# Moving the distance products of a pair behind the state sums at a pair's end

## The chip, the cores and the metric

The kernel runs on one core of a Trainium2 chip. The metric is the device time of one execution in microseconds, and lower is better. Three runs of the kernel before took 1349.14 to 1351.54 us, with a median of 1350.76 us. The profiled execution took 1350.77 us, so its own time and the median stand for each other; its span, from the first to the last instruction, is 1349.0 us.

## The reference, cut to what matters

The program is one decoder block over 16 batches of 256 tokens with 256 features: a selective state-space layer, an alignment of each batch against a context by dynamic time warping, and a mixture of 64 experts. Only the first and the start of the second are touched here.

```python
delta = softplus(x @ W_delta @ W_dt + b_dt)            # [b, l, d]
dA  = exp(delta[..., None] * A)                        # 16 states n for each feature d
dBx = delta[..., None] * Bm[:, :, None, :] * x[..., None]
def step(h, inp):                                      # over the 256 tokens
    dA_t, dBx_t, C_t = inp
    h = dA_t * h + dBx_t
    return h, einsum('bdn,bn->bd', h, C_t)
x = x + y + D * xn                                     # y: sum over the 16 states
# then, per batch, with small = ctx and large = layernorm(x):
D = sqrt(max(|a|^2 + |b|^2 - 2 a.b, 0))                # 256 x 256 distances
R = dtw(D); backtrack; gather and scatter-add
```

## The kernel before, in words

Two batches make a pair, and there are eight pairs, p = 0 to 7. The function `states` handles one pair in 16 slots, one for each state n. Features lie on the 128 partitions in two chunks, and the 512 tokens of a pair lie along the free dimension. Every engine has its own instruction stream, written by hand as one loop over the slots (`for p, n in slots`), and it executes what that loop emits in that order. Engines are held together by semaphores alone.

In slot n of pair p the engines do this for the recurrence:

- GpSimd multiplies the input by B for a state (`times_b`, L408).
- ScalarE computes the decay of the *next* slot's state, exp(delta * A), in two activations (`decay`, L682), one for each chunk, into the two PSUM banks st_da. There is one such bank for a chunk, so a half of the decay can be written only when VectorE's scan of the state before has read that half. It then copies C of the next slot to PSUM (`take_c`, L689).
- VectorE scans the next slot's state along the tokens (`scans`, L517, one scan for each chunk), and multiplies this slot's result by C (`times_c`, L525, into st_hc).
- TensorE adds that product to the running sum y in PSUM, turned to tokens on partitions (`total`, L940). At n = 0 it first opens the sum with D * xn (L934), which needs the sum of the pair before to have been read out.

At slot 0 of the next pair VectorE adds y to x (`add_y`, L531), once `total` of slot 15 is done; in its stream this stands behind `times_c` of slot 0. In slot 1 it takes the statistics of the new x (`mean_d`, L536 and L540).

Beside the recurrence the slots carry two other jobs. The pair p + 1 is prepared: among others ScalarE normalizes it (`normalize`, L634, in slots 1 and 2), TensorE turns it (`turn_x`, L847, slot 3) and ScalarE takes it from PSUM (`take_xt`, L643, slot 4). For the pair p - 1, whose state sum is done, the distances are made: its tokens and its context are turned, and at the end TensorE forms the distance products of each of its two batches. `products(p, 0)` and `products(p, 1)` (L918, L880, L922) write the PSUM banks st_w1 and st_w0. ScalarE takes each half with a Relu into st_dd (`take_d`, L754 and L752), and SyncE stores st_dd to memory in slot 5 of the pair after.

In the stream of TensorE `products(p - 1, 0)` stands ahead of `total` in slot 14, and `products(p - 1, 1)` ahead of `total` in slot 15. In the stream of ScalarE `take_d` of half 0 stands at the end of slot 15 and `take_d` of half 1 at the end of slot 0 of the next pair, both behind `decay` and `take_c` of their slot. Pairs 1 to 6 end in this way; in the last pair the products come after the loop.

Of the kernel before, what the change touches and what calls it, by code (L numbers as in the profile page):

```python
# [165 lines left out]
def states(K):  # L166
# [6 lines left out]
    with ExitStack() as c:  # L173
# [89 lines left out]
        real = lambda p: 0 <= p < NP  # L263
# [338 lines left out]
        def _(act):  # L602
# [82 lines left out]
            def take_c(k):  # L685
                act.wait_ge(c_in[k % CRING], k // CRING * 16 + 16)
                if k >= 2:
                    act.wait_ge(hc_ok, k - 1)
                nc.scalar.activation(c_ps[k % 2][:, :], c_sb[k % CRING], ACT.Copy).then_inc(c_ok, 1)  # L689
# [14 lines left out]
            def rough_scale_d(p):  # L704
                u = p % 2
                act.wait_ge(mean_d_ok, p + 1)
                nc.scalar.activation(log_d[u][:, :], mv_d[u][:, :, 1], ACT.Ln, bias=eps[:, :]).then_inc(logs_d, 1)
                act.wait_ge(logs_d, p + 1)
                nc.scalar.activation(rough_d[u][:, :], log_d[u][:, :], ACT.Exp, scale=-0.5).then_inc(rough_d_ok, 1)
# [30 lines left out]
            def take_d(p, h):  # L740
                u = p % 2
                act.wait_ge(d_mm, p * 2 + h + 1)
                if h == 0:
                    act.wait_ge(aa_ok, p + 1)
                    if p >= 2:
                        act.wait_ge(stored[0], landed(p - 2, 0))
                        act.wait_ge(stored[1], landed(p - 2, 1))
                for t in range(2 * h, 2 * h + 2):
                    at = slice(t % 2 * L, (t % 2 + 1) * L)
                    row = w_ps[1 - h][:, at]  # L750
                    if t % DIRS == 1:
                        m = nc.scalar.activation(dd[u][:, t, :], row[:, ::-1], ACT.Relu)  # L752
                    else:
                        m = nc.scalar.activation(dd[u][:, t, :], row, ACT.Relu, bias=aa[u][:, t:t + 1])  # L754
                m.then_inc(d_ok, 1)

            for p, n in slots:
                k = p * N + n
                if (p, n) == (-1, 15):
                    act.wait_ge(a_ok, 1)  # L760
                    decay(0)
                    take_c(0)
                if real(p) and k + 1 < NP * N:
                    decay(k + 1)
                    take_c(k + 1)
                a, d = real(p + 1), real(p - 1)
                if n == 0:
                    if real(p - 2):
                        take_d(p - 2, 1)
                if n == 1 and a:  # L770
                    normalize(p + 1, 0)
                if n == 2 and a:
                    normalize(p + 1, 1)
                if n == 3 and d:
                    squares(p - 1, (0, 1))
                if n == 4 and a:
                    take_xt(p + 1, 0)
                    take_xt(p + 1, 1)
                if n == 5 and d:
                    rough_scale_d(p - 1)  # L780
                    squares(p - 1, (2,))
                if n == 6:
                    if a:
                        take_lb(p + 1)
                    if d:
                        take_ct(p - 1, 0)
                        squares(p - 1, (3,))
                if n == 7:
                    if real(p + 2):
                        rough_scale(p + 2)  # L790
                    if d:
                        normalize_d(p - 1, (0, 1))
                if n == 8:
                    if a:
                        take_z(p + 1, 0)
                    if d:
                        normalize_d(p - 1, (2,))
                if n == 9:
                    if a:
                        take_z(p + 1, 1)  # L800
                    if d:
                        normalize_d(p - 1, (3,))
                if n == 10:
                    if a:
                        exp_z(p + 1)
                        log_z(p + 1)
                if n == 11:
                    if d:
                        take_st(p - 1, 0)
                if n == 12 and d:  # L810
                    take_st(p - 1, 1)
                    square_st(p - 1)
                if n == 13:
                    if d:
                        take_ct(p - 1, 1)
                    if p == LASTP:
                        squares(p, (0, 1))
                if n == 14 and p == LASTP:
                    squares(p, (2, 3))
                if n == 15 and d:  # L820
                    take_d(p - 1, 0)
            p = LASTP
            rough_scale_d(p)
            normalize_d(p, (0, 1))
            take_d(p - 1, 1)
# [9 lines left out]
        def _(pe):  # L835
# [72 lines left out]
            def products(p, h):  # L908
                pe.wait_ge(st_ok, p * 2 + 2)
                if h == 0:  # L910
                    pe.wait_ge(ct_ok, p * 2 + 2)
                    pe.wait_ge(sq2_ok, p + 1)
                    pe.wait_ge(aa_ok, p + 1)
                of_batch = slice(h * L, (h + 1) * L)
                for t in range(2 * h, 2 * h + 2):
                    at = slice(t % 2 * L, (t % 2 + 1) * L)
                    for c_ in range(DC):
                        nc.tensor.matmul(w_ps[1 - h][:, at], ct_sb[:, c_, t * P:(t + 1) * P], st_sb[:, c_, of_batch],  # L918
                                         start=(c_ == 0), stop=False)
                    if t % DIRS:  # L920
                        squares_mirrored(w_ps[1 - h][:, at], p, t, False)
                    m = nc.tensor.matmul(w_ps[1 - h][:, at], ones[:, :], sq2[:, of_batch], start=False, stop=True)  # L922
                m.then_inc(d_mm, 1)

            def total(k):
                p, n = divmod(k, N)
                if n == 0:
                    if p == 0:
                        pe.wait_ge(diag_ok, DC)
                    else:  # L930
                        pe.wait_ge(x_ok, p * 2)
                    for t in range(PTT):
                        for dh in range(DC):
                            nc.tensor.matmul(y_ps[t // 2][:, t % 2, dh * P:(dh + 1) * P],  # L934
                                             xt[p % 2][:, dh, t * P:(t + 1) * P], diag[:, dh, :],
                                             start=(t % 2 == 0 and dh == 0), stop=False)
                pe.wait_ge(hc_ok, k + 1)
                for t in range(PTT):
                    for dh in range(DC):
                        m = nc.tensor.matmul(y_ps[t // 2][:, t % 2, dh * P:(dh + 1) * P],  # L940
                                             hc_sb[k % RING][:, dh, t * P:(t + 1) * P], K.ident[:, :], start=False,
                                             stop=(n == N - 1 and t % 2 == 1 and dh == DC - 1))
                m.then_inc(summed, 1)

            for p, n in slots:
                a, d = real(p + 1), real(p - 1)
                if n == 3 and a:
                    turn_x(p + 1, 0)
                    turn_x(p + 1, 1)
                if n == 5:  # L950
                    if a:
                        low_rank(p + 1)
                    if d:
                        turn_ctx(p - 1, 0)
                if n == 7 and a:
                    steps(p + 1, 0)
                    steps(p + 1, 1)
                if n == 10 and d:
                    turn_s(p - 1, 0)
                if n == 11 and d:  # L960
                    turn_s(p - 1, 1)
                if n == 12 and d:
                    turn_ctx(p - 1, 1)
                if n >= 14 and p == LASTP:
                    total(p * N + n)
                    continue
                if n == 14 and d:
                    products(p - 1, 0)
                if n == 15 and d:
                    products(p - 1, 1)  # L970
                if real(p):
                    total(p * N + n)

            p = LASTP
            products(p - 1, 0)
# [1377 lines left out]
```

## Time and profile before

| what | value |
|---|---|
| runs, median (lowest to highest) | 1350.76 us (1349.14 to 1351.54) |
| profiled execution: time, span | 1350.77 us, 1349.0 us |
| mean granted TensorE clock | 0.865 |
| busy: PE, DVE, ACT, POOL | 974.3, 910.1, 560.9, 659.4 us |
| the stage `states` on VectorE | up to about 540 us of the span |

PE is the row of matmuls, PEld that of weight loads, DVE is VectorE, ACT ScalarE, POOL GpSimd. The shares are averages over stages with different limits, so the stage of the change is read by itself. In rows in order of time, the first number is the start and the second the time from the first start to the last end of the instructions that the row merges; "x16" is how many there are. The trace records each of these 32-bit matmuls as two, so one `total` of 8 matmuls is "x16". An interval in brackets at the end is the time for which the engine stood idle before the row, and behind the arrow is what ended it. The start of the next row on an engine can lie about 0.1 us ahead of the end of the one before.

### The profile page before, as it was taken

The numbers are of one execution on the slowest core, as the hardware profiler recorded it, in microseconds if no ns is written. First come the engines' busy times: TensorE is split into PE (matmuls) and PEld (weight loads), VectorE is DVE, ScalarE is ACT, GpSimd is POOL, SyncE is SP. The second block draws the span as 40 slices with busy tenths as digits, with TensorE's granted clock in tenths as the row PEclk, the third lists the DMA queues.
The fourth block names the chain that finished last, engine by engine and source line by source line (L and its number), as shares of the span: only waits on it lengthen the run. The fifth ranks groups of instructions, "written<-read, shape, count | busy, mean of one in ns | idle before, by whom it ended". The sixth has DMA issues, their size and how long they took to land. (4 is left out here: it accounts for less than half of the span.)

```text
span 1349.0 us, 20322 instructions
## 1 busy us (share of the span) xinstructions
PE 974.3 (72%) x6561; PEld 892.1 (66%) x6561; DVE 910.1 (67%) x2069; ACT 560.9 (42%) x1247; POOL 659.4 (49%) x599
## 2 busy tenths in 40 slices
PE   3667877787878768477400587299999999999940
PEld 1556766676767667466400476199999999999940
DVE  2999999999999996688798687223333333333318
ACT  3667686868777764344100364012212122222200
POOL 5987868778787861100100077444343444544420
PEclk8899999999999999555555798599999999999985
DMA  7544465565556551122204011298888989989729
GB/s 220 182 130 153 148 174 160 143 182 149 172 150 185 162 168 42 25 42 53 65 0 125 21 51 56 56 331 266 272 271 281 290 283 300 299 298 307 268 72 343
DMA packets 163528, 232.58 MB, mean 172 GB/s; under 512 B 34380, under 2 KB 87996, under 8 KB 162656
## 3 DMA queue, kind: packets, MB, share of 16 engines
q1 hardware_dynamic: 145808, 207.79, 50.2%
q0 software_dynamic: 11280, 19.06, 4.3%
q10 hardware_dynamic: 6336, 4.44, 1.0%
q8 instruction: 53, 0.87, 0.3%
q14 instruction: 51, 0.42, 0.1%
HBM read 203.08 MB, written 23.95 MB: 168 GB/s over the span
## 5 line engine op out<-in xcount | busy, mean ns | idle before, releaser
L940 PE MATMUL st_y_ps<-ident,st_hc 128*128 128x128 f32 x2048 | 271.4, 289 | 115.7 <-DVE st_hc L525 115.7
L940 PEld LDWEIGHTS st_y_ps<-ident,st_hc 128*128 128x128 f32 x2048 | 253.5, 201 | 138.4 <-DVE st_hc L525 137.7
L408 POOL TENSOR_TENSOR st_u<-st_dx,codes 128x1024 f32<-128x1024 f32 x128 | 298.9, 2357 | 42.9 <-DVE st_h L517 42.4
L517 DVE TENSOR_TENSOR_SCAN st_h<-st_da,st_u 128x512 f32<-128x512 f32 x256 | 298.5, 1210 | 9.6 <-POOL st_u L408 9.6
L2079 PE MATMUL mo_h<-mo_xt,w 128*128 128x128 f32 (+17 forms) x2048 | 279.7, 288 | 1.9 <-DVE mo_xt L2176 1.9
L2079 PEld LDWEIGHTS mo_h<-mo_xt,w 128*128 128x128 f32 x2048 | 269.4, 192 | 6.3 <-issue 2.5
L2182 DVE TENSOR_TENSOR mo_inter<-mo_silu,mo_h 128x128 f32<-128x128 f32 (+17 forms) x256 | 78.0, 304 | 247.8 <-ACT mo_silu L2153 245.2
L682 ACT ACTIVATE st_da<-st_delta,st_a_neg 128x510 f32<-128x510 f32 x256 | 171.7, 685 | 66.9 <-DVE st_h L517 60.1
L2020 POOL DMA_INDIRECT outs<-mo_o,choice x95 | 93.4, 983 | 206.2 <-DVE mo_o L2193 192.7
L2153 ACT ACTIVATE mo_silu<-mo_h 128x128 f32<-128x128 f32 (+17 forms) x256 | 74.2, 290 | 284.3 <-PE mo_h L2079 284.3
L525 DVE TENSOR_TENSOR st_hc<-st_h,st_cps 128x1024 f32<-128x1024 f32 x128 | 153.5, 1200 | 0.0
L2013 POOL DMA_INDIRECT mo_xg<-xn,table x93 | 90.0, 968 | 34.7 <-issue 28.1
L1210 PE MATMUL wv_e<-wv_r,wv_shift 128*128 128x1 f32 x274 | 75.9, 348 | 40.7 <-DVE wv_r L1148 40.1
L1210 PEld LDWEIGHTS wv_e<-wv_r,wv_shift 128*128 128x128 f32 x274 | 68.5, 312 | 48.4 <-issue 46.4
L689 ACT ACTIVATE st_cps<-codes 128x512 f32<-128x512 f32 x128 | 76.7, 599 | 39.4 <-DVE st_hc L525 38.7
L2093 PE MATMUL mo_ot_ps<-mo_inter,wo 128*128 128x190 f32 (+16 forms) x512 | 84.7, 299 | 0.0
L1525 POOL DMA_INDIRECT bucket<-ex_row,ex_slot x64 | 62.1, 970 | 40.4 <-DVE ex_slot L1695 21.2
L2085 PE MATMUL mo_o_ps<-wo,mo_inter 128*128 128x256 f32 x256 | 73.9, 392 | 0.0
L2093 PEld LDWEIGHTS mo_ot_ps<-mo_inter,wo 128*128 128x128 f32 x512 | 73.6, 190 | 0.0
L1200 ACT ACTIVATE wv_r<-wv_e,wv_edge_big 128x1 f32<-128x1 f32 x137 | 35.8, 261 | 64.6 <-PE wv_e L1210 64.6
L1812 ACT ACTIVATE ex_apart<-ex_col,ex_mid 128x256 f32<-128x256 f32 x32 | 14.3, 498 | 94.9 <-DVE ex_mid L1590 94.9
L1277 POOL MEMSET tb_shift<- 128x128 f32 x1 | 0.2, 205 | 109.0 <-POOLq L1037 109.0
(329 smaller groups left out, 1356.0 us busy)
## 6 DMA issues: line engine op xcount, KB each, us to landing
codes<-bc SPq DMA_DIRECT2D x256, 256.0 KB, 3.7
w<-in_L_ffn_w_dram SPq DMA_DIRECT2D x128, 512.0 KB, 5.3
wo<-in_L_ffn_wo_dram SPq DMA_DIRECT2D x64, 512.0 KB, 7.2
co_got<-outs SPq DMA_DIRECT2D x16, 512.0 KB, 6.2
wave<-dist SPq DMA_DIRECT2D x16, 274.0 KB
x<-in_x_dram SPq DMA_DIRECT2D x8, 512.0 KB, 8.8
st_cx<-in_ctx_dram SPq DMA_DIRECT2D x8, 512.0 KB, 4.2
dist<-st_dd SPq DMA_DIRECT2D x32, 128.0 KB, 2.9
```

The lines of the kernel that those rows point to most:

```text
L408: nc.gpsimd.tensor_tensor(u_sb[k % URING][:, :, :], dx[p % 2][:, :, :], over_chunks(b_sb[k % BRING]), ALU.mult).then_inc(u_ok, 1)
L517: nc.vector.tensor_tensor_scan(h_sb[k % HRING][:, dh, :], da_ps[dh][:, :], u_sb[k % URING][:, dh, :], 0.0, ALU.mult, ALU.add).then_inc(h_o ...
L525: nc.vector.tensor_tensor(hc_sb[k % RING][:, :, :], h_sb[k % HRING][:, :, :], over_chunks(c_ps[k % 2][:, :]), ALU.mult).then_inc(hc_ok, 1)
L682: nc.scalar.activation(by_batch(da_ps[dh][:, :]), by_batch(delta[p % 2][:, dh, :]), ACT.Exp, scale=a_neg[:, dh, n:n + 1]).then_inc(da_ok, 1)
L689: nc.scalar.activation(c_ps[k % 2][:, :], c_sb[k % CRING], ACT.Copy).then_inc(c_ok, 1)
L940: m = nc.tensor.matmul(y_ps[t // 2][:, t % 2, dh * P:(dh + 1) * P], hc_sb[k % RING][:, dh, t * P:(t + 1) * P], K.ident[:, :], start=False, ...
L1210: nc.tensor.matmul(e_ps[t % 4][:, 0:1], K.shift[:, :], r[:, t + 1, SW:SW + 1], start=True, stop=True).then_inc(e_mm, 1)
L2013: nc.gpsimd.indirect_dma_start(xg[k % XR][0:n, a, :], None, K.xn_dram[:, :], bass.IndirectOffsetOnAxis(ap=K.table[0:n, at:at + 1], axis=0) ...
L2020: nc.gpsimd.indirect_dma_start(K.outs_dram[:, :], bass.IndirectOffsetOnAxis(ap=K.choice[0:n, at:at + 1], axis=0), o_sb[k % XR][0:n, a, :], ...
L2079: ins = nc.tensor.matmul(h_ps[m][:, i, 0:n], K.w[r][i][:, c_, m * P:(m + 1) * P], xt[u][:, c_, 0:n], start=(c_ == 0), stop=(c_ == DC - 1))
L2093: ins = nc.tensor.matmul(ot_ps[:, c_, 0:n], K.w[r][2][:, m, c_ * P:(c_ + 1) * P], inter[m][:, 0:n], start=(m == 0 and c_ == 0), stop=(m == ...
L2182: nc.vector.tensor_tensor(inter[m][:, 0:n], silu[m][:, 0:n], h_ps[m][:, 1, 0:n], ALU.mult).then_inc(inter_ok, 1)
```

## The change

The instructions stay the same. `products` of half 0 moves from ahead of `total` of slot 14 to behind `total` of slot 15; `products` of half 1 moves from ahead of `total` of slot 15 to behind `total` of slot 0 of the next pair. Each `take_d` moves one slot later in ScalarE's stream.

```diff
@@ ScalarE, loop over the slots
                 a, d = real(p + 1), real(p - 1)
-                if n == 0:
-                    if real(p - 2):
-                        take_d(p - 2, 1)
+                if n == 0 and real(p - 2):
+                    take_d(p - 2, 0)
+                if n == 1 and real(p - 2):
+                    take_d(p - 2, 1)
                 if n == 1 and a:
                     normalize(p + 1, 0)
...
-                if n == 15 and d:
-                    take_d(p - 1, 0)
             p = LASTP
+            take_d(p - 1, 0)
             rough_scale_d(p)
@@ TensorE, loop over the slots
-                if n == 14 and d:
-                    products(p - 1, 0)
-                if n == 15 and d:
-                    products(p - 1, 1)
                 if real(p):
                     total(p * N + n)
+                if n == 15 and d:
+                    products(p - 1, 0)
+                if n == 0 and real(p - 2):
+                    products(p - 2, 1)
```

TensorE's stream in the kernel before, from the distance products of half 0 in slot 14 to `total` of slot 15 (L918, L922, L880 and L922 are one half of the products, L940 is `total`):

```order
L918 MATMUL st_w<-st_st,st_ct 128x256 x2
L922 MATMUL st_w<-st_sq,st_ones 128x256
L918 MATMUL st_w<-st_st,st_ct 128x256 x2
L880 MATMUL st_w<-st_aa,st_mirror 128x256
L922 MATMUL st_w<-st_sq,st_ones 128x256
L940 MATMUL st_y_ps<-ident,st_hc 128x128 x8
L918 MATMUL st_w<-st_st,st_ct 128x256 x2
L922 MATMUL st_w<-st_sq,st_ones 128x256
L918 MATMUL st_w<-st_st,st_ct 128x256 x2
L880 MATMUL st_w<-st_aa,st_mirror 128x256
L922 MATMUL st_w<-st_sq,st_ones 128x256
L940 MATMUL st_y_ps<-ident,st_hc 128x128 x8
```

Each half stands ahead of one `total`, which therefore comes after it. The same stream in the changed kernel, directly behind `total` of slot 15 (L934 opens the sum of the next pair):

```order
L918 MATMUL st_w<-st_st,st_ct 128x256 x2
L922 MATMUL st_w<-st_sq,st_ones 128x256
L918 MATMUL st_w<-st_st,st_ct 128x256 x2
L880 MATMUL st_w<-st_aa,st_mirror 128x256
L922 MATMUL st_w<-st_sq,st_ones 128x256
L934 MATMUL st_y_ps<-st_diag,st_xt 128x128 x8
L940 MATMUL st_y_ps<-ident,st_hc 128x128 x8
L918 MATMUL st_w<-st_st,st_ct 128x256 x2
L922 MATMUL st_w<-st_sq,st_ones 128x256
L918 MATMUL st_w<-st_st,st_ct 128x256 x2
L880 MATMUL st_w<-st_aa,st_mirror 128x256
L922 MATMUL st_w<-st_sq,st_ones 128x256
```

Half 1 now stands behind the opening of the next pair's sum and its first `total`, and `total` of slot 1 follows it.

ScalarE's stream in the kernel before, from `take_c` of slot 15 (the first row) to `normalize` in slot 1 (the last row; st_w1 is half 0, st_w0 is half 1, L682 is `decay`):

```order
L689 ACTIVATE st_cps0<-codes 128x512
L754 ACTIVATE st_dd0<-st_w1,st_aa0 128x256
L752 ACTIVATE st_dd0<-st_w1 128x256
L682 ACTIVATE st_da0<-st_delta0,st_a_neg 128x2x255
L682 ACTIVATE st_da1<-st_delta0,st_a_neg 128x2x255
L689 ACTIVATE st_cps1<-codes 128x512
L754 ACTIVATE st_dd0<-st_w0,st_aa0 128x256
L752 ACTIVATE st_dd0<-st_w0 128x256
L682 ACTIVATE st_da0<-st_delta0,st_a_neg 128x2x255
L682 ACTIVATE st_da1<-st_delta0,st_a_neg 128x2x255
L689 ACTIVATE st_cps0<-codes 128x512
L634 ACTIVATE st_xn<-x,st_nmr1,st_rstd1 128x256 x2
```

Half 0 stands ahead of the decay of state 1, and half 1 ahead of the decay of state 2. The same stretch of the changed kernel:

```order
L689 ACTIVATE st_cps0<-codes 128x512
L682 ACTIVATE st_da0<-st_delta0,st_a_neg 128x2x255
L682 ACTIVATE st_da1<-st_delta0,st_a_neg 128x2x255
L689 ACTIVATE st_cps1<-codes 128x512
L754 ACTIVATE st_dd0<-st_w1,st_aa0 128x256
L752 ACTIVATE st_dd0<-st_w1 128x256
L682 ACTIVATE st_da0<-st_delta0,st_a_neg 128x2x255
L682 ACTIVATE st_da1<-st_delta0,st_a_neg 128x2x255
L689 ACTIVATE st_cps0<-codes 128x512
L754 ACTIVATE st_dd0<-st_w0,st_aa0 128x256
L752 ACTIVATE st_dd0<-st_w0 128x256
L634 ACTIVATE st_xn<-x,st_nmr1,st_rstd1 128x256 x2
```

The decay of state 1 now stands ahead of half 0, and the decay of state 2 between the halves; the decay of state 3 follows the last row in both kernels. The streams of VectorE, GpSimd and SyncE are the same in both kernels. The streams differ at the ends of pairs 1 to 6, six places, and nowhere else.

## Rows read from the trace of the kernel before

**Rows 1.** The page's groups: line, engine, operation; busy, mean; idle before, releaser.

```profile
L517 DVE TENSOR_TENSOR_SCAN st_h<-st_da,st_u 128x512 f32<-128x512 f32 x256 | 298.5, 1210 | 9.6 <-POOL st_u L408 9.6
...
L682 ACT ACTIVATE st_da<-st_delta,st_a_neg 128x510 f32<-128x510 f32 x256 | 171.7, 685 | 66.9 <-DVE st_h L517 60.1
```

**Rows 2.** Busy time in the stretch of one pair: length; busy us; TensorE clock; DMA.

```profile
161.00:223.00 62.00, 46.30 (x336) 40.82 (x336) 60.22 (x68) 46.52 (x87) 48.28 (x35) 1.00 0.55 163
```

**Rows 3.** Waits of VectorE to 545 us: total, times, longest.

```profile
DVE x L531 <- PE st_y_ps L940: 12.9, 7, 2.8
```

**Rows 4.** VectorE in order of time, end of pair 2 and start of pair 3.

```profile
154.78 1.20 DVE L525 TENSOR_TENSOR st_hc<-st_h,st_cps 128x1024 f32<-128x1024 f32 x1
155.90 2.34 DVE L517 TENSOR_TENSOR_SCAN st_h<-st_da,st_u 128x512 f32<-128x512 f32 x2
158.15 1.20 DVE L525 TENSOR_TENSOR st_hc<-st_h,st_cps 128x1024 f32<-128x1024 f32 x1
161.03 1.29 DVE L531 TENSOR_TENSOR x<-x,st_y_ps 128x512 f32<-128x512 f32 x2 [1.68 <-PE st_y_ps L940]
162.23 2.33 DVE L517 TENSOR_TENSOR_SCAN st_h<-st_da,st_u 128x512 f32<-128x512 f32 x2
...
167.32 2.30 DVE L517 TENSOR_TENSOR_SCAN st_h<-st_da,st_u 128x512 f32<-128x512 f32 x2
...
177.37 2.34 DVE L517 TENSOR_TENSOR_SCAN st_h<-st_da,st_u 128x512 f32<-128x512 f32 x2
```

**Rows 5.** TensorE in order of time, the same place.

```profile
151.21 1.03 PE L918 MATMUL st_w<-st_st,st_ct 128*128 128x256 f32 x4
...
154.23 1.95 PE L940 MATMUL st_y_ps<-ident,st_hc 128*128 128x128 f32 x16
156.02 1.03 PE L918 MATMUL st_w<-st_st,st_ct 128*128 128x256 f32 x4
...
159.04 1.95 PE L940 MATMUL st_y_ps<-ident,st_hc 128*128 128x128 f32 x16
162.37 2.05 PE L934 MATMUL st_y_ps<-st_diag,st_xt 128*128 128x128 f32 x16 [1.38 <-DVE x L531]
164.26 3.74 PE L940 MATMUL st_y_ps<-ident,st_hc 128*128 128x128 f32 x32
170.79 2.05 PE L940 MATMUL st_y_ps<-ident,st_hc 128*128 128x128 f32 x16 [2.80 <-DVE st_hc L525]
```

**Rows 6.** ScalarE in order of time, the same place.

```profile
159.24 0.47 ACT L754 ACTIVATE st_dd<-st_w,st_aa 128x256 f32<-128x256 f32 x1 [2.36 <-PE st_w L922]
...
159.88 1.30 ACT L682 ACTIVATE st_da<-st_delta,st_a_neg 128x510 f32<-128x510 f32 x2
...
161.62 1.08 ACT L634 ACTIVATE st_xn<-x,st_nmr,st_rstd 128x256 f32<-128x256 f32 x2
...
174.73 1.07 ACT L643 ACTIVATE st_xt<-st_w 128x512 f32<-128x512 f32 x2
175.68 1.39 ACT L682 ACTIVATE st_da<-st_delta,st_a_neg 128x510 f32<-128x510 f32 x2
```

**Rows 7.** VectorE, end of pair 6 and start of pair 7; end of pair 7.

```profile
463.20 1.20 DVE L525 TENSOR_TENSOR st_hc<-st_h,st_cps 128x1024 f32<-128x1024 f32 x1
...
469.44 1.29 DVE L531 TENSOR_TENSOR x<-x,st_y_ps 128x512 f32<-128x512 f32 x2 [1.68 <-PE st_y_ps L940]
...
475.74 2.30 DVE L517 TENSOR_TENSOR_SCAN st_h<-st_da,st_u 128x512 f32<-128x512 f32 x2
...
523.41 1.28 DVE L531 TENSOR_TENSOR x<-x,st_y_ps 128x512 f32<-128x512 f32 x2 [2.80 <-PE st_y_ps L940]
```

**Rows 8.** TensorE's sums elsewhere: after a long wait, after a middling one, and undisturbed.

```profile
41.84 6.13 PE L940 MATMUL st_y_ps<-ident,st_hc 128*128 128x128 f32 x32 [11.80 <-DVE st_hc L525]
...
418.81 3.62 PE L940 MATMUL st_y_ps<-ident,st_hc 128*128 128x128 f32 x16 [2.80 <-DVE st_hc L525]
...
519.53 3.84 PE L940 MATMUL st_y_ps<-ident,st_hc 128*128 128x128 f32 x32 [1.31 <-DVE st_hc L525]
```

## The prediction

> **What bounds the kernel now.** The page's groups show VectorE's scans waiting for GpSimd once at the start and for nothing else [rows 1]. The busy times of one pair say the same for the whole engine: in a pair of 62.00 us VectorE works 60.22 us, while TensorE and ScalarE work about 46 [rows 2]. So in this stage time is lost or won only where VectorE stands idle. The table of waits gives one such place that comes back: `add_y` (L531) waits for TensorE's sum, 12.9 us in 7 waits, the longest 2.8 [rows 3]. In order of time the wait is 1.68 us at the end of pair 2 [rows 4] and again of pair 6 [rows 7]; the longest, 2.80 us at the end of pair 7 [rows 7], is left as it is. So 12.9 - 2.8 = 10.1 us stand at the six changed places.
>
> Why it waits is seen on TensorE [rows 5]. Products of half 0 start at 151.21 and hold the engine 3.02 us (to 154.23), `total` of slot 14 holds it 1.79 (to 156.02), half 1 again 3.02 (to 159.04), and only then comes `total` of slot 15, whose input was ready at 154.78 + 1.20 = 155.98 [rows 4].
>
> The row that matters as much is on ScalarE [rows 6]. At slot 0 its stream waits 2.36 us at `take_d` of half 1 (159.24), and the decay of state 2 starts right behind it, at 159.88. That decay needs the scan of state 1, of 155.90 to 158.24, so its last input was there 1.6 us before it ran: it was held by the instruction ahead of it in the stream. VectorE doesn't show this, since its scan of state 2 (162.23) stood behind the waiting `add_y`. One cover hides the other.
>
> **The change, part by part: the first wait.** I lay the new streams over the end of pair 2.
> - With half 0 and half 1 gone from slots 14 and 15, `total` of slot 15 starts 0.05 us after its input, as L934 does after `add_y` (161.03 + 1.29 = 162.32, start 162.37): 155.98 + 0.05 = 156.03. After a wait 16 records hold TensorE 1.89 us (162.37 to 164.26), so it is free at 157.92 [rows 4, 5].
> - `add_y` then finds its sum and starts when VectorE is free, at 158.15 + 1.11 = 159.26 (a product of this form gives way 1.11 to 1.12 us after its start, 154.78 to 155.90). It ends at 160.55, and VectorE could scan state 2 at 159.26 + 1.20 = 160.46. The wait of 1.68 us is gone [rows 4].
> - Products of half 0 run on TensorE from 157.92 to 160.94. ScalarE's `take_d` starts 0.20 us after TensorE's next row (159.04 against 159.24), at 161.14, and gives way 0.64 us later (159.24 to 159.88), at 161.78. Queued behind it stands the decay of state 2. Its first half takes 0.69 us [rows 1], to 162.47, and VectorE can scan at 162.50. The signal from ScalarE to VectorE is in no row here; I take 0.03 us, and the rows bound it by 0 and the 0.20 that ScalarE waits after TensorE.
> So state 2 is scanned at 162.50 instead of 162.23: the first gain is spent, and 0.27 us more.
>
> **The second wait.** TensorE goes on at 160.94: L934 (needs `add_y`, done at 160.55) 1.79 us, `total` of slot 0 1.79 us, half 1 3.02 us, to 167.54. ScalarE takes half 1 at 167.74 and is free at 168.38. Behind that stands `normalize`, two activations; those take 1.08 us, and two of a like size let the next start 0.95 after (174.73 to 175.68) [rows 6]. I take 1.00 between the two. The decay of state 3 thus starts at 169.38, its first half ends at 170.07, and VectorE scans at 170.10. Before, that scan started at 167.32, and VectorE would be ready for it at 162.50 + 5.09 = 167.59 [rows 4]. The place comes out 170.10 - 167.32 = 2.78 us later than before, after all gains.
>
> From there on the pattern of before returns, shifted. The decay of state 4 needs the scan of state 3 and ScalarE free of the second half of `normalize`; that ends about 172.1, against a scan of state 4 due at 173.46. SyncE stores st_dd in slot 5, behind a load that needs `take_c` of state 3 (about 171), and `take_d` is done by 168.4. GpSimd's squares read nothing that moved. The last pair's end has the same streams in both kernels.
>
> At the sixth place there is no pair left to normalize. The same steps from the row at 463.20 [rows 7]: sum at 464.45, free at 466.34; half 0 to 469.36; 1.79 + 1.79 to 472.94; half 1 to 475.96; ScalarE 476.16 to 476.80; with 0.72 the scan is at 477.52, against 475.74 before: 1.78 us.
>
> **Sum:** 5 x 2.78 + 1.78 = 15.7 us on the profiled 1350.77 us, which is also the median: 1366.5 us. Nothing after this stage is touched, and VectorE has no idle time before pair 7's end that could give any of it back.
>
> **Unknown costs.** The signal is worth 0 to +0.17 us a place, +1.0 in all; `normalize` -0.05 to +0.08, -0.3 to +0.4. TensorE's wait ahead of `total` of slot 2 grows from 2.80 us [rows 5] to about 4.3 (167.54 + 1.79 to 173.59). At 418.81 a sum behind a wait of 2.80 took 3.62 us, close to double [rows 8]. Were `total` of slot 2 and the turning of x behind it (1.04 us undisturbed, an estimate from 1.89 us for 16 like records) both doubled, x would be taken 1.5 to 2 us late; ScalarE is then due 1.0 us before the scan of state 6 needs it (decay's first half ends 175.68 + 0.69 = 176.37, scan 177.37 [rows 4, 6]), so at most some 0.6 to 1.0 us comes through, at five places 0 to +5. I take 0, as the doubled sum at 418.81 is followed by no wait of VectorE [rows 3]. A gain beyond 10.1 us is excluded: VectorE has no more idle time there. The three runs spread 2.4 us.
>
> The Trainium skill has a rule that speaks to this ("TensorE: Matmul & The Clock Gate", section "HAM oscillation — how this bites in real kernels"): matmuls behind a long wait start at the slow clock, and pay for it each time. By it all five sums of slot 2 would be slow, and the time would lie toward the upper of the two ends just worked out; by the rows at 170.79 (full speed) and 418.81 (slow), both behind 2.80 us, it happens at some places and costs nothing seen.
>
> **Rivals.**
> 1. *The wait goes and none comes: faster.* If both waits of ScalarE stayed under cover, the 6 x 1.68 us are won: 1340.7 us. For it: ScalarE works 46.5 of 62 us, and its wait of 2.36 us has cost VectorE nothing so far. Against: the cover was the wait that is removed. It decides at the scan of state 2: half 0 would have to leave TensorE 2.04 us earlier (162.50 - 160.46), and half 1 2.5 us earlier, while `total` of slot 15 ahead of them can't start before 155.98.
> 2. *Only the first wait changes hands.* If half 1 were taken in time, only 0.27 us a place remains: 6 x 0.27 = 1.6 us, 1352.4 us. For it: a small error of mine on the second wait would be needed six times. Against: 2.5 us are no small error, and TensorE has L934, a sum and half 1 to do in a row.
> 3. *TensorE slows down inside the chain.* A loss as at 41.84, where 32 records took 6.13 us against 3.84 [rows 8], in the chain of each place adds 2.3 us: 6 x 2.3 = 13.8, 1380.3 us. For it: without the products TensorE works less in slots 14 and 15, with two waits of some 1.4 us. Against: 519.53 comes behind 1.31 us at full speed, and the pair from 161 to 223 was granted 1.00 throughout [rows 2, 8].
>
> **How the numbers follow.** Forecast 0.80, rival 1 0.05, rival 2 0.05, rival 3 0.10. A measurement of this kernel tells about 0.2% (2.7 us) from no change, so rival 2 counts as the same, and the forecast and rival 3 as slower. The forecast's own range, with the unknown costs and the spread of the runs, is 1364 to 1371 us. For 8 times in 10 I widen its lower end by 2 us toward rival 2: 1362 to 1371.
>
> **What would show it.** In the changed profile `add_y` no longer waits for L940 at six places. In its place ScalarE waits at L754 for TensorE about 4.5 us for half 0 (from 156.6) and about 4 us for half 1; VectorE's scans (L517) wait for L682 twice a place, about 2.0 and 2.4 us, some 25 us in all, where no scan waited for ScalarE before. A pair goes from 62.0 to 64.8 us. If L517 shows no wait for L682, the forecast is wrong; if it shows one wait a place, rival 2 is nearer; if L918 or L940 there take nearly double, rival 3.

## The result and the profile after

The changed kernel takes 1367.64 us, the median of 6 runs (1366.14 to 1370.32). The kernel before, run beside it, takes 1351.15 us (1349.14 to 1353.44). The ratio is 1.0124, with a 95% interval of 1.0107 to 1.0141: slower by 16.5 us. The prediction was 1366.5 us. The profiled execution took 1368.14 us, its span is 1366.3 us.

The groups of the page, in the columns of [rows 1]:

```profile
L517 DVE TENSOR_TENSOR_SCAN st_h<-st_da,st_u 128x512 f32<-128x512 f32 x256 | 298.5, 1209 | 35.5 <-ACT st_da L682 25.8
...
L682 ACT ACTIVATE st_da<-st_delta,st_a_neg 128x510 f32<-128x510 f32 x256 | 170.7, 684 | 53.8 <-DVE st_h L517 46.9
```

The work of the scans is the same (298.5 us), but the idle time ahead of the scans has gone from 9.6 to 35.5 us, and ScalarE's decay (L682) now ends most of it. The waits of the stage show the exchange, in the columns of [rows 3]:

```profile
ACT st_dd L754 <- PE st_w L922: 60.2, 13, 8.8
...
DVE st_h L517 <- ACT st_da L682: 25.8, 12, 2.4
...
DVE x L531 <- PE st_y_ps L940: 2.8, 1, 2.8
```

The six waits of `add_y` are gone; the one that is left is that of the last pair. In their place the scans wait twelve times for the decay, two at each of the six places. ScalarE's own waits for the products are 60.2 us now; they are the source, not the cost. In the kernel before they were 29.6 us:

```profile
ACT st_dd L754 <- PE st_w L922: 29.6, 13, 8.8
```

VectorE in order of time at the first of the six places, to be laid beside [rows 4] (this execution came to this place 1.65 us later, so differences of starts count, not the starts):

```profile
156.43 1.20 DVE L525 TENSOR_TENSOR st_hc<-st_h,st_cps 128x1024 f32<-128x1024 f32 x1
157.54 2.34 DVE L517 TENSOR_TENSOR_SCAN st_h<-st_da,st_u 128x512 f32<-128x512 f32 x2
159.79 1.20 DVE L525 TENSOR_TENSOR st_hc<-st_h,st_cps 128x1024 f32<-128x1024 f32 x1
160.91 1.29 DVE L531 TENSOR_TENSOR x<-x,st_y_ps 128x512 f32<-128x512 f32 x2
164.26 2.34 DVE L517 TENSOR_TENSOR_SCAN st_h<-st_da,st_u 128x512 f32<-128x512 f32 x2 [2.07 <-ACT st_da L682]
...
171.83 2.34 DVE L517 TENSOR_TENSOR_SCAN st_h<-st_da,st_u 128x512 f32<-128x512 f32 x2 [2.39 <-ACT st_da L682]
```

`add_y` follows the product without a wait, and then the two scans stand idle 2.07 and 2.39 us. Why, is on ScalarE, against [rows 6]:

```profile
162.80 0.47 ACT L754 ACTIVATE st_dd<-st_w,st_aa 128x256 f32<-128x256 f32 x1 [4.47 <-PE st_w L922]
163.18 0.38 ACT L752 ACTIVATE st_dd<-st_w 128x256 f32<-128x256 f32 x1
163.44 1.30 ACT L682 ACTIVATE st_da<-st_delta,st_a_neg 128x510 f32<-128x510 f32 x2
164.66 0.60 ACT L689 ACTIVATE st_cps<-codes 128x512 f32<-128x512 f32 x1
169.40 0.47 ACT L754 ACTIVATE st_dd<-st_w,st_aa 128x256 f32<-128x256 f32 x1 [4.14 <-PE st_w L922]
169.77 0.38 ACT L752 ACTIVATE st_dd<-st_w 128x256 f32<-128x256 f32 x1
170.03 1.08 ACT L634 ACTIVATE st_xn<-x,st_nmr,st_rstd 128x256 f32<-128x256 f32 x2
171.02 1.29 ACT L682 ACTIVATE st_da<-st_delta,st_a_neg 128x510 f32<-128x510 f32 x2
```

ScalarE sits 4.47 us at the take of half 0 and 4.14 us at that of half 1, and both times the decay that VectorE wants is queued behind. A scan starts 0.12 to 0.13 us after the first half of its decay (0.69 us) is out: 163.44 + 0.69 = 164.13, scan at 164.26, and 171.02 + 0.69 = 171.71, scan at 171.83.

TensorE, from the sum of slot 15 on, against [rows 5]:

```profile
157.69 2.05 PE L940 MATMUL st_y_ps<-ident,st_hc 128*128 128x128 f32 x16 [1.31 <-DVE st_hc L525]
159.58 1.03 PE L918 MATMUL st_w<-st_st,st_ct 128*128 128x256 f32 x4
...
162.60 1.95 PE L934 MATMUL st_y_ps<-st_diag,st_xt 128*128 128x128 f32 x16
164.39 1.95 PE L940 MATMUL st_y_ps<-ident,st_hc 128*128 128x128 f32 x16
166.17 1.03 PE L918 MATMUL st_w<-st_st,st_ct 128*128 128x256 f32 x4
...
169.20 1.95 PE L940 MATMUL st_y_ps<-ident,st_hc 128*128 128x128 f32 x16
175.33 3.78 PE L940 MATMUL st_y_ps<-ident,st_hc 128*128 128x128 f32 x16 [4.19 <-DVE st_hc L525]
178.91 1.89 PE L847 MATMUL st_w<-ident,st_xn 128*128 128x128 f32 x8
```

The chain has the durations of before: 1.89, 3.02, 1.79, 1.78, 3.03 us. Only the sum of slot 2, behind a wait of 4.19 us, takes 3.78 us instead of about 2, and the turning of x behind it 1.89 instead of 1.04.

### The profile page after: what moved, and what is told of

Same layout as the page of the kernel before. It is cut to its first block and busy times, and to the rows that moved or that the text cites. A ratio compares the mean times of both kernels' runs of the same rounds, so it can differ in the third digit from the quotient of the medians.

```text
span 1366.3 us, 20322 instructions
## 1 busy us (share of the span) xinstructions
PE 987.2 (72%) x6561; PEld 903.9 (66%) x6561; DVE 910.9 (67%) x2069; ACT 559.9 (41%) x1247; POOL 659.1 (48%) x599
## 5 line engine op out<-in xcount | busy, mean ns | idle before, releaser
L940 PE MATMUL st_y_ps<-ident,st_hc 128*128 128x128 f32 x2048 | 281.3, 296 | 129.5 <-DVE st_hc L525 129.5
L940 PEld LDWEIGHTS st_y_ps<-ident,st_hc 128*128 128x128 f32 x2048 | 262.0, 208 | 152.9 <-DVE st_hc L525 152.5
L517 DVE TENSOR_TENSOR_SCAN st_h<-st_da,st_u 128x512 f32<-128x512 f32 x256 | 298.5, 1209 | 35.5 <-ACT st_da L682 25.8
L682 ACT ACTIVATE st_da<-st_delta,st_a_neg 128x510 f32<-128x510 f32 x256 | 170.7, 684 | 53.8 <-DVE st_h L517 46.9
```

The lines of the kernel that those rows point to most:

```text
L517: nc.vector.tensor_tensor_scan(h_sb[k % HRING][:, dh, :], da_ps[dh][:, :], u_sb[k % URING][:, dh, :], 0.0, ALU.mult, ALU.add).then_inc(h_o ...
L682: nc.scalar.activation(by_batch(da_ps[dh][:, :]), by_batch(delta[p % 2][:, dh, :]), ACT.Exp, scale=a_neg[:, dh, n:n + 1]).then_inc(da_ok, 1)
```

## The experiments

Two explanations were to be told apart. *Theory A*, that of the prediction: TensorE's new order gives `add_y` its gain, and the loss is made by ScalarE alone, which executes its stream in order and stands at a take while the next decay is queued behind it. *Rival B*: the loss comes from TensorE itself, which now does the products in the way of the next pair, waits longer and runs slow behind that wait.

### ScalarE's takes later still

TensorE's stream is that of the changed kernel.

```diff
-                if n == 0 and real(p - 2):
+                if n == 1 and real(p - 2):
                     take_d(p - 2, 0)
-                if n == 1 and real(p - 2):
+                if n == 3 and real(p - 2):
                     take_d(p - 2, 1)
```

> TensorE keeps the changed order; ScalarE takes half 0 in slot 1 instead of 0 (behind the decay of state 2) and half 1 in slot 3 instead of 1. Theory A (the loss is ScalarE's decays held behind the waiting takes): both waits of the scans for L682 go, add_y waits for nothing, so 6 x 1.68 = 10.1 us are won against the kernel before: about 1341 us, up to 1343 if the slow sums behind TensorE's longer wait reach VectorE. Theory B (the loss comes from TensorE: later products, a longer wait, slow sums): the time stays near 1367 us, as TensorE's stream is that of the changed kernel.

Measured: 1339.64 us (1339.00 to 1340.34), ratio to the kernel before 0.9898, interval 0.9879 to 0.9917. It beats both kernels. VectorE's waits in the stage:

```profile
DVE st_h L517 <- POOL st_u L408: 9.6, 1, 9.6
...
DVE x L531 <- PE st_y_ps L940: 2.8, 1, 2.8
```

No scan waits for ScalarE any more, and `add_y` waits in the last pair only. ScalarE is not held when it comes to half 1:

```profile
161.06 0.47 ACT L754 ACTIVATE st_dd<-st_w,st_aa 128x256 f32<-128x256 f32 x1 [1.12 <-PE st_w L922]
...
169.50 0.46 ACT L754 ACTIVATE st_dd<-st_w,st_aa 128x256 f32<-128x256 f32 x1
```

With one and the same stream on TensorE, the place of two short pieces of ScalarE's stream decides between 1367.6 and 1339.6 us. Rival B falls: TensorE's order by itself costs nothing, it gains. (TensorE's long wait ahead of the sum of slot 2 is gone in this run too; what a slow sum there costs is left to the next experiment.) The steady distance of two `add_y` is 60.22 us against 62.00 before:

```profile
159.17 1.28 DVE L531 TENSOR_TENSOR x<-x,st_y_ps 128x512 f32<-128x512 f32 x2
...
219.39 1.28 DVE L531 TENSOR_TENSOR x<-x,st_y_ps 128x512 f32<-128x512 f32 x2
```

So the trace accounts for 6 x 1.78 = 10.7 us, near the 10.1 expected, and the two profiled executions differ by as much (1350.77 and 1339.97 us). The ratio says 13.8 us, with an interval from 11.2 to 16.4; the kernel before ran a little higher in that comparison (1352.75 us) than in the first one. Where the other 3 us come from isn't settled. What follows the last `add_y`, which no edit touches, took 824.5 to 827.2 us in the eight profiled executions, so differences of that size also arise outside the stage.

### Only half 1 behind the sum of slot 15

```diff
-                if n == 0:
-                    if real(p - 2):
-                        take_d(p - 2, 1)
+                if n == 1 and real(p - 2):
+                    take_d(p - 2, 1)
...
                 if n == 14 and d:
                     products(p - 1, 0)
+                if real(p):
+                    total(p * N + n)
                 if n == 15 and d:
                     products(p - 1, 1)
-                if real(p):
-                    total(p * N + n)
```

This is an edit of the kernel before; half 0 and its take in slot 15 stay there.

> Half 0 of the products stays where the kernel before has it, with its take in slot 15; only half 1 goes behind the sum of slot 15, and its take goes to slot 1, behind the decay of state 2. Theory A: half 1 leaves TensorE about 5 us before the decay of state 3 is due, no scan waits, add_y doesn't wait: 1341 us, and no wait of TensorE over 3 us ahead of the sum of slot 2. Theory B: half of the moved products, so about half of the loss: 1359 us.

Measured: 1339.98 us (1338.75 to 1341.94), ratio 0.9901, interval 0.9879 to 0.9922. Again no scan waits for ScalarE, and a pair takes 60.23 us. So the whole gain needs one half to be moved, not two. One detail of the expectation held, and what it was meant to say didn't: TensorE's wait ahead of the sum of slot 2 was under 3 us, but the sum ran slow all the same (L939 and L921 are the lines L940 and L922 in this kernel).

```profile
168.72 3.49 PE L939 MATMUL st_y_ps<-ident,st_hc 128*128 128x128 f32 x16 [2.54 <-DVE st_hc L525]
```

3.49 us behind a wait of 2.54 us, and VectorE lost nothing by it: another piece against rival B.

### ScalarE's order alone

The changed kernel with TensorE's lines of the kernel before (`products` ahead of `total` in slots 14 and 15).

> TensorE's order of before with ScalarE's order of the changed kernel (takes in slots 0 and 1). Theory A: the products are done before ScalarE comes to them, nothing is held, add_y waits 1.68 us at six places as before: 1351 us, no change. Rival C (the later takes themselves cost, as the banks st_w and ScalarE's slots 0 and 1 are occupied longer): some us slower, 1354 us or more.

Measured: 1352.36 us, ratio 0.9995, interval 0.9982 to 1.0008: no change. VectorE's wait is back in its old place, 13.4 us against 12.9 before (one of the seven is 2.16 us instead of 1.68):

```profile
DVE x L531 <- PE st_y_ps L940: 13.4, 7, 2.8
```

Late takes cost nothing in themselves, so rival C of that expectation falls too. TensorE's new order cost nothing either where the takes came late enough, in the first experiment. So the loss is in the pairing, where a take follows its product by too little. TensorE's new order with ScalarE's takes where the kernel before has them was not run.

### One wait instead of two

```diff
-                if n == 0 and real(p - 2):
-                    take_d(p - 2, 0)
                 if n == 1 and real(p - 2):
+                    take_d(p - 2, 0)
                     take_d(p - 2, 1)
```

> The changed kernel, but half 0 is taken in slot 1 directly ahead of half 1, so that the decay of state 2 is ahead of both. Theory A with the waits in one chain (the second wait ends when half 1 is done, whatever went before): VectorE loses the same time in one wait: L517 waits for L682 six times, about 4.5 us each (3.5 at the sixth), time as the changed kernel, 1366 to 1368 us. Rival D (each wait costs its own 2 to 2.4 us): the first is gone, about 1354 to 1356 us.

Measured: 1369.03 us (1366.44 to 1371.29), ratio 1.0116, interval 1.0092 to 1.0141, as the changed kernel.

```profile
DVE st_h L517 <- ACT st_da L682: 26.5, 7, 4.6
```

```profile
171.98 2.34 DVE L517 TENSOR_TENSOR_SCAN st_h<-st_da,st_u 128x512 f32<-128x512 f32 x2 [4.56 <-ACT st_da L682]
```

The first wait is gone (the seventh entry is a wait of 0.17 us, once, at state 6 of the first place), and the scan of state 3 waits 4.56 us instead of 2.07 + 2.39 = 4.46. The price of a place is set by where the chain ends, when half 1 leaves TensorE, and not by the sum of the waits along it. Whoever removes the first wait alone wins nothing.

### The first wait alone

```diff
-                if n == 1 and real(p - 2):
+                if n == 3 and real(p - 2):
                     take_d(p - 2, 1)
```

> The changed kernel, but half 1 is taken in slot 3 (behind the decay of state 4) instead of slot 1; half 0 stays in slot 0. This leaves the first wait alone. Theory A: the scan of state 2 still waits about 2.07 us for L682 at six places (12.4 us), the scan of state 3 doesn't wait at all, add_y doesn't either: 6 x (2.07 - 1.68) = 2.3 us over before in the trace's own count of waits, ratio 1.001 to 1.002. Rival B (TensorE's order alone): ratio 1.012, as the changed kernel.

Measured: 1354.26 us (1352.89 to 1356.16), ratio 1.0020, interval 1.0010 to 1.0029. VectorE's waits:

```profile
DVE st_h L517 <- ACT st_da L682: 12.4, 6, 2.1
```

Six waits of 2.07 us, as expected. From the first to the last `add_y` the trace has 366.50 us (160.79 to 527.29) against 362.38 before (161.03 [rows 4] to 523.41 [rows 7]), 4.12 us more. The first `add_y` of before was itself 1.78 us late, so 2.3 us of it are the six places. This is the prediction's "0.27 us more" a place, by itself; it measures 0.39. It also answers the prediction's second rival: that outcome exists, but only when half 1 is taken elsewhere.

### `normalize` ahead of the take of half 1

```diff
-                if n == 1 and real(p - 2):
-                    take_d(p - 2, 1)
                 if n == 1 and a:
                     normalize(p + 1, 0)
+                if n == 1 and real(p - 2):
+                    take_d(p - 2, 1)
```

> The changed kernel with normalize of slot 1 ahead of the take of half 1 instead of behind it. Theory A with my term of 1.00 us for normalize on the held chain: normalize runs while ScalarE would wait, so the scan of state 3 waits 1.4 instead of 2.39 us at five places, 5 us less than the changed kernel: ratio to before 1.008 to 1.009 (1362 to 1363 us). Rival: if VectorE's second wait were set by something other than ScalarE's held chain, no change, ratio 1.012.

Measured: 1364.20 us (1363.06 to 1365.91), ratio 1.0097, interval 1.0080 to 1.0114; the ratio expected lies in the interval.

```profile
169.19 2.34 DVE L517 TENSOR_TENSOR_SCAN st_h<-st_da,st_u 128x512 f32<-128x512 f32 x2 [1.42 <-ACT st_da L682]
```

The second wait shrinks from 2.39 to 1.42 us, by 0.97. From the first to the last `add_y` the changed kernel has 380.88 us (160.91 to 541.79) and this one 375.92 (159.24 to 535.16): 5.0 us less, five times the term of 1.00 us that the prediction gave `normalize`.

## Why the prediction was right

- *The gain that is spent.* `add_y` lost its 1.68 us at six places and keeps 2.80 us in the last pair: as said.
- *The first wait.* Forecast: ScalarE held about 4.5 us, the scan 2.0 us late. Measured 4.47 and 2.07, the latter at all six places.
- *The second wait.* Forecast: about 4 us on ScalarE, 2.4 on the scan. Measured 4.14 and 2.39 at five places, and 1.41 at the sixth, where there is nothing to normalize. The waits of VectorE add up to 25.8 us, against "some 25".
- *The sum.* From the first to the last `add_y` the trace has 380.88 - 362.38 = 18.5 us more; the first `add_y` of before was itself 1.78 us late, so 16.7 us are the change's. The runs say 16.5, the forecast 15.7. A pair went to 64.9 to 65.1 us and not to 64.8. The last `add_y`, to be laid beside the last of [rows 7]:

```profile
541.79 1.28 DVE L531 TENSOR_TENSOR x<-x,st_y_ps 128x512 f32<-128x512 f32 x2 [2.80 <-PE st_y_ps L940]
```

The path was forecast right: at the first place the steps on TensorE and ScalarE, from the sum of slot 15 to the decay of state 3, each came out within about 0.01 us of the forecast. Two terms of the sum were sized too small, and they make up nearly all of the missing 1.0 us. One is the signal from ScalarE to VectorE, taken as 0.03 us out of a range of 0 to 0.20. It measured 0.13 us ahead of the scan of state 2 and 0.12 ahead of that of state 3 (164.13 to 164.26, 171.71 to 171.83). Only the second of them moves the end of a place, so it adds about 0.1 us at each of six places, 0.6 in all. The other is the slow sum of slot 2, for which the prediction took 0 out of "0 to +5". At the first place x is taken late, and the scan of state 6 starts 0.22 us late (VectorE's product and the scan behind it):

```profile
180.80 1.20 DVE L525 TENSOR_TENSOR st_hc<-st_h,st_cps 128x1024 f32<-128x1024 f32 x1
182.14 2.34 DVE L517 TENSOR_TENSOR_SCAN st_h<-st_da,st_u 128x512 f32<-128x512 f32 x2
```

Those starts lie 1.34 us apart; undisturbed it is 1.11 to 1.12. At the second place the same two starts lie 1.20 apart, and at the fifth 1.12; over the five places the scan of state 6 is late by 0.3 us in all. It is 0.22 us at most where up to 1 was allowed for. The split between the two terms is read from this trace; the experiment on the first wait, where no scan of state 6 is late, shows the signal without the slow sum, as most of the step from 0.27 to 0.39 us a place.

The Trainium skill's rule on the clock ("TensorE: Matmul & The Clock Gate", section "HAM oscillation — how this bites in real kernels") is that matmuls behind a long wait start slow and pay each time. It agrees with this trace better than the reading that I preferred: behind a wait of 4.19 us the sum of slot 2 took 3.78 us at all five places, where behind 2.80 us it had been slow at some and fast at others [rows 5, 8]. What it costs the kernel is another matter, and here little.

## What to carry to other kernels

An engine with its own in-order stream pays for a wait with everything that is queued behind it, so before a producer is moved later, the consumer's next instructions are to be read, not its idle share: ScalarE was busy 46.5 of 62 us and still held VectorE up. A wait that costs nothing may be covered by the very wait that a change removes, as ScalarE's 2.36 us were here. When a producer moves by a slot, move the consumer so far that nothing behind it comes late (in the first experiment ScalarE still waited 1.12 us for half 0, and no scan waited for ScalarE); a slot or two more, at no cost in work, turned 16 us of loss into over 10 us of gain.

## What the runs showed of the hardware that was not expected

After 4.19 us without work TensorE's granted clock was 0.50, its lower level of 1.2 GHz, through the whole next sum, in the stretch that this row of busy times covers (columns as in [rows 2]):

```profile
175.30:178.90 3.60, 3.57 (x16) 3.57 (x17) 3.60 (x4) 2.86 (x8) 2.59 (x2) 0.50 0.99 218
```

In the kernel with half 1 alone behind the sum, a wait of only 2.54 us led to 3.49 us for the same sum, while in the kernel before one of 2.80 us at the like place led to 2.05 [rows 5]. So the length of the wait just ahead doesn't decide it alone. And a listed wait of VectorE costs about 0.1 us more than its listed length, as its next row starts some 0.1 us ahead of the end of the one before only if nothing is waited for. Taking away a listed wait of 1.68 us shortened a pair by 1.78 (62.00 to 60.22 us), and a listed wait of 2.07 alone lengthens a pair by 2.18 (60.22 to 62.40).
